# Later TensorE parts of routing and layer norm, and a separate semaphore for the bias loads, in a macaron block of MoE, attention and MoE

**Profiler page.** One profiled execution on the slowest core, in us unless ns is written; L12 is line 12 of the kernel. 1 busy time (PEld: TensorE's weight loads), 2 busy tenths in 40 slices (PEclk: granted clock), 3 DMA queues, 4 the chain that ended last, 5 costly groups with the idle time before them and its releaser, 6 DMA issues.

```text
span 615.7 us, 11892 instructions
## 1 busy us (share of the span) xinstructions
PE 531.8 (86%) x3497; PEld 450.1 (73%) x3497; DVE 358.6 (58%) x1423; ACT 343.8 (56%) x1040; POOL 292.1 (47%) x291
## 2 busy tenths in 40 slices
PE   2568897996999899789999798998798979999992
PEld 2467786875867789667879667888577868987991
DVE  4578857665534764654754746655646574445463
ACT  3134564763655677335677255874255757887730
POOL 1068642178877410277510377500677027747254
PEclk9978998997999999979899899999799999999996
DMA  8911220523331220311220322223112124364243
GB/s 233 313 59 48 91 70 24 155 70 102 94 84 52 70 83 2 81 48 52 75 81 2 87 54 66 67 64 78 31 52 69 59 83 135 85 188 122 75 127 92
DMA packets 76557, 52.69 MB, mean 86 GB/s; under 512 B 5968, under 2 KB 72400, under 8 KB 76496
## 3 DMA queue, kind: packets, MB, share of 16 engines
q1 hardware_dynamic: 68304, 35.14, 20.0%
q0 software_dynamic: 8192, 16.79, 9.3%
HBM read 26.35 MB, written 25.56 MB: 84 GB/s over the span
## 4 chain that ended last, share of the span: by engine, by line
PE 61%; DVE 13%; issue 9%; POOL 7%; DMA 5%; ACT 3%; SPq 1%; POOLq 0%; ACTq 0%; DVEq 0%
PE ps L931 13%; PE ps L787 7%; PE ps L788 6%; PE ps L789 6%; PE ps L975 5%; PE ps L952 5%; POOL gath L601 5%; PE ps L999 4%; PE ps L987 3%; PE ps L947 3%; POOL slots L579 3%; PE ps L856 2%; DMA xs<-slots 2%; DVE tiles_f L1157 2%; PE ps L813 2%
## 5 line engine op out<-in xcount | busy, mean ns | idle before, releaser
L714 ACT ACTIVATE silu<-ps 128x256 f32<-128x256 f32 x248 | 95.9, 387 | 118.1 <-PE ps L789 117.1
L601 POOL DMA_INDIRECT gath<-slot_out,slot x128 | 122.7, 959 | 78.9 <-issue 58.6
L579 POOL DMA_INDIRECT slots<-xg,slot x128 | 127.1, 993 | 45.6 <-issue 37.8
L931 PEld LDWEIGHTS ps<-weights_out,hidT 128*128 128x128 f32 x736 | 109.5, 194 | 22.5 <-issue 9.5
L931 PE MATMUL ps<-weights_out,hidT 128*128 x736 | 117.2, 283 | 1.1 <-DVE x L1238 0.6
L590 POOL TENSOR_TENSOR xg<-ln,gate 128x1024 f32<-128x1024 f32 x16 | 30.0, 1895 | 171.2 <-DVE gate L1147 147.8
L787 PE MATMUL ps<-weights,rowsT_hi 128*128 x184 | 92.4, 502 | 11.0 <-DVE rowsT_lo L1033 10.6
L1230 DVE TENSOR_TENSOR hid<-silu,ps 128x256 f32<-128x256 f32 x184 | 76.9, 418 | 42.6 <-ACT silu L714 41.3
L1033 DVE TENSOR_TENSOR rowsT_lo<-ps,rowsT_hi 128x128 fp32r<-128x128 f32 x184 | 53.2, 289 | 74.1 <-ACT rowsT_hi L736 73.3
L734 ACT COPY hidT<-ps 128x256 f32<-128x256 f32 x184 | 69.0, 375 | 24.3 <-PE ps L952 19.1
L952 PE MATMUL ps<-ident,hid 128*128 128x128 f32 x368 | 71.9, 278 | 4.4 <-DVE hid L1230 4.4
(11 more groups left out here) (117 smaller groups left out, 971.2 us busy)
## 6 DMA issues: line engine op xcount, KB each, us to landing
xs<-slots SPq DMA_DIRECT2D x40, 256.0 KB
slot_out<-yb SPq DMA_DIRECT2D x8, 768.0 KB, 4.5
slot_out<-yb SPq DMA_DIRECT2D x8, 704.0 KB, 4.5
x<-in_L_attn_x SPq DMA_DIRECT2D x4, 512.0 KB, 6.5
slots<-yb SPq DMA_DIRECT2D x4, 512.0 KB, 6.5
slots<-xg,slot POOLq DMA_INDIRECT x128
gath<-slot_out,slot POOLq DMA_INDIRECT x128, 2.5
out<-x SPq DMA_DIRECT2D x8, 256.0 KB
```

Source lines behind the costliest of these rows:

```text
L579: nc.gpsimd.indirect_dma_start(out=slots_d[u % 2][:, :], out_offset=bass.IndirectOffsetOnAxis(ap=slots[u % 3][:, k, t:t + 1], axis=0), in_ ...
L601: nc.gpsimd.indirect_dma_start(out=gath[:, u % 2, t, k, :], out_offset=None, in_=y_d[u % 2][:, :], in_offset=bass.IndirectOffsetOnAxis(ap= ...
L714: nc.scalar.activation(silu[:, i % 2, :], ps[:, MID_BANK + i % 2, 0:F], ACT.Silu).then_inc(silu_done, 1)
L931: last = nc.tensor.matmul(ps_y, hidden_of(g, c), out_weights_of(g, c), start=c == 0, stop=c == FC - 1)
```

**Timings so far.**

| | before |
|---|---|
| median of 3 runs | 619.62 us (618.4 to 621.14) |
| profiled execution, time | 617.47 us |
| profiled execution, span | 615.7 us |
| TensorE (PE) busy | 531.8 us, 86% |
| TensorE weight load (PEld) busy | 450.1 us, 73% |
| VectorE (DVE) busy | 358.6 us, 58% |
| ScalarE (ACT) busy | 343.8 us, 56% |
| GpSimd (POOL) busy | 292.1 us, 47% |
| TensorE clock granted, mean | 0.95 |
| chain that ended last, on TensorE | 61% |
| the same, on DVE / issue / POOL / DMA | 13% / 9% / 7% / 5% |

**Task.**

```python
def ffn(x):                                  # x: 4096 x 128, already layer-normed
    topv, topi = top_k(x @ router, 2)
    gates = sigmoid(masked_to_topk)          # zero for experts that weren't chosen
    routed_in = x[None] * gates[:, :, None]
    h = silu(routed_in @ w_in[e]) * (routed_in @ w_swiglu[e])
    out = sum over e of h @ w_out[e]
    shared = (silu(x @ w_in_sh.T) * (x @ w_swiglu_sh.T)) @ w_out_sh.T
    return shared + out

x = x + 0.5 * ffn(layernorm(x))
x = x + attention(layernorm(x))              # qkv = x @ W_qkv.T + b_qkv, causal, one head of 128
x = x + 0.5 * ffn(layernorm(x))
```

**Patch.** The places of TensorE's parts, and of what follows from them on the other engines, are moved later by two to six slots: "transpose", "high", "low", "score" up to "gate_inv" by 2 (half a tile), "gate_silu" by 2, "rank", "count", "count_up" and all parts behind them by 6. The two bias loads count on a semaphore of their own, so that the setup of TensorE waits for four loads and not for six. The Q bias is scaled beside the first part of the expert weights, and ScalarE waits for that before its first addition of the bias.

```diff
--- before.py
+++ after.py
@@ -80,15 +80,15 @@
               + [(6, "variance", 0), (7, "halve", 0), (8, "seed", 0)]
               + [(9 + n, "newton", n) for n in range(9)] + [(18, "mean", 0)]
               + [(20 + 2 * t, "ln", t) for t in range(T)]
-              + [(30 + 8 * h, "transpose", h) for h in range(2)] + [(33 + 8 * h, "high", h) for h in range(2)])
-LOW_PARTS = [(36 + 8 * h, "low", h) for h in range(2)]
-ROUTE_ONLY = [(40, "score", 0), (41, "score", 1), (48, "score", 2), (49, "score", 3), (52, "score_hi", 0),
-              (53, "score_add", 0), (54, "top", 0), (55, "top", 1), (56, "top_at", 0), (57, "top_at", 1),
-              (58, "expert", 0), (59, "onehot", 0), (60, "member", 0), (61, "gate_fix", 0), (62, "gate_in", 0),
-              (63, "gate_inv", 0), (62, "rank", 0), (63, "count", 0), (64, "gate_silu", 0),
-              (66, "count_up", 0), (67, "gate", 0), (68, "tiles", 0), (69, "tiles_f", 0), (70, "ends", 0),
-              (71, "starts", 0), (72, "start_slots", 0), (73, "slot_rank", 0), (74, "picked", 0), (75, "slot_sum", 0),
-              (76, "slots", 0), (77, "owner_cmp", 0), (78, "owner_sum", 0), (79, "owner", 0)]
+              + [(32 + 8 * h, "transpose", h) for h in range(2)] + [(35 + 8 * h, "high", h) for h in range(2)])
+LOW_PARTS = [(38 + 8 * h, "low", h) for h in range(2)]
+ROUTE_ONLY = [(42, "score", 0), (43, "score", 1), (50, "score", 2), (51, "score", 3), (54, "score_hi", 0),
+              (55, "score_add", 0), (56, "top", 0), (57, "top", 1), (58, "top_at", 0), (59, "top_at", 1),
+              (60, "expert", 0), (61, "onehot", 0), (62, "member", 0), (63, "gate_fix", 0), (64, "gate_in", 0),
+              (65, "gate_inv", 0), (68, "rank", 0), (69, "count", 0), (66, "gate_silu", 0),
+              (72, "count_up", 0), (73, "gate", 0), (74, "tiles", 0), (75, "tiles_f", 0), (76, "ends", 0),
+              (77, "starts", 0), (78, "start_slots", 0), (79, "slot_rank", 0), (80, "picked", 0), (81, "slot_sum", 0),
+              (82, "slots", 0), (83, "owner_cmp", 0), (84, "owner_sum", 0), (85, "owner", 0)]
 ATTN_IN_ONLY = ([(45 + 5 * c, "qk", c) for c in range(4)] + [(48 + 5 * c, "qk_out", c) for c in range(4)]
                 + [(64 + 2 * c, "v", c) for c in range(4)] + [(68 + 4 * c, "v_out", c) for c in range(2)])
 PARTS = {ROUTE: sorted(NORM_PARTS + LOW_PARTS + ROUTE_ONLY, key=lambda p: p[0]),
@@ -338,7 +338,7 @@
 
 
         x_in = [sem(f"x_in{b}") for b in range(UNITS)]
-        router_in, small_in, experts_in = sem("router_in"), sem("small_in"), sem("experts_in")
+        router_in, small_in, biases_in, experts_in = sem("router_in"), sem("small_in"), sem("biases_in"), sem("experts_in")
         zeros_set, pool_chain, consts = sem("zeros_set"), sem("pool_chain"), sem("consts")
         zeroed = [sem("zeroed0"), sem("zeroed1")]
         router_hi, router_lo = sem("router_hi"), sem("router_lo")
@@ -363,7 +363,7 @@
         out_stored = sem("out_stored")
         attT_done, qk_ps, qk_done = sem("attT_done"), sem("qk_ps"), sem("qk_done")
         v_ps, v_done = sem("v_ps"), sem("v_done")
-        bias_added = sem("bias_added")
+        bias_added, bias_scaled = sem("bias_added"), sem("bias_scaled")
         s_ps, nbias_done, prob_done = sem("s_ps"), sem("nbias_done"), sem("prob_done")
         pT_ps, pT_done = sem("pT_ps"), sem("pT_done")
         o_ps, o_done = sem("o_ps"), sem("o_done")
@@ -517,9 +517,9 @@
             sp.dma_start(raw_small[:, 6 * D:9 * D].rearrange("p (c d) -> p c d", d=D),
                          wqkv_d.rearrange("(c p) d -> p c d", p=P)).then_inc(small_in, 16)
             with nc.allow_non_contiguous_dma(reason="one bias per partition"):
-                sp.dma_start(bias_qk[:], bqkv_d[0:2 * D].rearrange("(c p) -> p c", p=P)).then_inc(small_in, 16)
+                sp.dma_start(bias_qk[:], bqkv_d[0:2 * D].rearrange("(c p) -> p c", p=P)).then_inc(biases_in, 16)
             sp.dma_start(bias_v[:], bqkv_d[2 * D:3 * D].rearrange("(a d) -> a d", a=1).to_broadcast([P, D])
-                         ).then_inc(small_in, 16)
+                         ).then_inc(biases_in, 16)
             def load_x(b):
                 sp.dma_start(x[:, b * T:(b + 1) * T, :], x_tiles[:, b * T:(b + 1) * T, :]).then_inc(x_in[b], 16)
 
@@ -605,7 +605,7 @@
 
             def add_bias(b):
 
-                pool.wait_ge(small_in, 16 * 6)
+                pool.wait_ge(biases_in, 16 * 2)
                 for done in (ln_even, ln_odd):
                     pool.wait_ge(done, T // 2 * (NORMS.index((ATTN_IN, b)) + 1))
                 to = x[:, b * T:(b + 1) * T, :]
@@ -698,6 +698,8 @@
             def attn_in_part(b, what, k):
                 norm_part(ATTN_IN, b, what, k)
                 if what == "qk_out":
+                    if k == 0:
+                        act.wait_ge(bias_scaled, 1)
                     act.wait_ge(qk_ps, 4 * b + k + 1)
                     nc.scalar.activation(qkT[:, k // 2, half(k % 2)], ps[:, qk_bank(k), :], ACT.Identity,
                                          bias=bias_qk[:, k // 2:k // 2 + 1]).then_inc(qk_done, 1)
@@ -795,7 +797,7 @@
 
             def setup():
                 pe.wait_ge(consts, 1)
-                pe.wait_ge(small_in, 16 * 6)
+                pe.wait_ge(small_in, 16 * 4)
                 for j in range(SMALL):
                     last = nc.tensor.transpose(ps[:, j // 4, (j % 4) * P:(j % 4 + 1) * P],
                                                raw_small[:, j * P:(j + 1) * P], ident[:])
@@ -1034,10 +1036,12 @@
 
             def setup_low():
                 dve.wait_ge(small_hi, 1)
-                low(mid_part(E, MID_LO), small_mid, mid_part(E, MID_HI))
-                nc.vector.tensor_scalar(bias_qk[:, 0:1], bias_qk[:, 0:1], SCALE, None, ALU.mult).then_inc(small_lo, 1)
+                low(mid_part(E, MID_LO), small_mid, mid_part(E, MID_HI)).then_inc(small_lo, 1)
 
             def weights_part(e):
+                if e == 0:
+                    dve.wait_ge(biases_in, 16 * 2)
+                    nc.vector.tensor_scalar(bias_qk[:, 0:1], bias_qk[:, 0:1], SCALE, None, ALU.mult).then_inc(bias_scaled, 1)
                 dve.wait_ge(experts_hi, e + 1)
                 low(mid_part(e, MID_LO), raw_mid_of(e), mid_part(e, MID_HI)).then_inc(experts_lo, 1)
```

**Estimate beforehand.** The prediction took TensorE, busy for 86% of the span, to bound the kernel. It summed 619.6 - 2.2 (start) - 4 (rank) + 1.2 (attention boundaries) = 614.6 us, with 8 in 10 for 609 to 619.5 us.

**Effect.** New time over old: 0.9894, so faster.

The kernel takes 612.0 us (median of 7 runs, 607.77 to 614.21), the kernel before beside it 618.4 us (median of 7, 614.95 to 621.14). The ratio is 0.9894, with a 95% interval of 0.9861 to 0.9927: the change is faster by 1.1%.

A forecast was written before the change was run, and what follows sets the result against it.

The forecast's parts named there:

- the start: Start of the kernel: weight turns no longer wait for the bias_v load and begin 2.4 us earlier; 2.2 us gained.
- rank: Rank products' waits for member, 8.9 us in all: about 6 us go, a third is lost again, 4 us stay.
- the boundaries of attention: Attention's start in three middle runs: the first row maximum waits behind POOL's scaling block; 0.4 us each, 1.2 us lost.

The follow-up runs named there:

- the places together: New table of parts, with the waits for six loads and the Q bias scaling as before, against the kernel before: 612.83 us against 618.91, ratio 0.9911.

**Why the total was right and the steps were not.**

The forecast was 614.6 us with 609 to 619.5, 5.0 us off the kernel before, and 0.64 for faster by over 0.5%; measured were 612.0 us beside 618.4, 6.4 us off, and a ratio of 0.9894. The total held, in part by luck. The sum had three terms, 2.2 us from the start, 4 us from rank, and 1.2 us against, and left out the term that turned out the largest, 7.1 us in the trace. Two terms that came out worse took most of it back: by tile 20 the start had become a lag of 1.1 us, and the boundaries of attention cost 3.25 us.

**The step that failed** is the one not taken: the half tile for the turning of the normalized rows and for the router products had no term in the sum, though the diff moves them. This is the main cause of the measured outcome. With these parts alone moved by two slots the kernel took 608.94 us beside 618.06 (ratio 0.9842), and in the trace the seven stretches in which rows are turned and scored were 7.11 us shorter, against 7.13 us with the whole change. With the rest of the chain moved by half a tile and these parts left in place, the time was 621.29 us beside 618.06, and those stretches were the same to 0.2 us. The reason is late starts of TensorE behind a DVE part that has just ended. Between tiles 20 and 31 there were three: before, the transposes started 0.10 us after the DVE's last normalizing had ended and the router products 0.06 us after lnT_lo, 0.3 to 0.7 us late each and 1.4 us in all; that stretch got 1.49 us shorter. Over the seven stretches such late starts come to about 5.7 of the 7.1 us (my estimate, from the starts of neighbouring rows); the remaining 1.4 us have no cause shown. The forecast went by the list of waits but passed over its rows for these two lines, 2.8 us named "issue" and 1.1 us for lnT_lo (3.9 us before, 1.2 us after), and nearly half of the 5.7 us has no row at all: of the 1.4 us between tiles 20 and 31 one piece of 0.49 us is printed.

**Rank, forecast at 4 us.** The waits for member went from 8.9 to 2.2 us, so that part of the step came true. Moving rank and what follows by one tile in the kernel before, and nothing else, gave 614.71 us beside 618.91, that is 4.2 us. In the three stretches with the rank products (tiles 31 to 42, 50 to 62, 180 to 188) the whole change gained 4.65 us, of which some 2.8 remain when the granted clock, higher there than before, is allowed for (my estimate, at 0.55 us for each microsecond lost to the lower level). But the outcome doesn't hang on it: with the bias loads on their own semaphore and everything half a tile later, so that rank kept its old distance to member, these waits grew to 13.6 us and the kernel still took 612.51 us beside 618.91 (0.9909, the whole change has 0.9894 with intervals that overlap). In the traces the whole change gains 0.7 us on that kernel in the stretches with rank and 0.7 us at the boundaries of attention, and has lost 1.5 us to it by tile 20: there it is 1.1 us behind the kernel before, and that kernel 0.4 us ahead.

**The start, forecast at 2.2 us.** Mechanism right, worth too large. The transposes of the weights started at 7.11 us and not 9.27, and the first router product at 17.94 and not 20.75. The bias part alone gave a ratio of 0.9973, that is 1.7 us (0.4 to 3.0), but its trace keeps 0.74 us by tile 20: the DVE's cast there took 4.07 us beside POOL's scaling (0.92 before), and TensorE waited 3.71 us behind it for the DVE's sum into x (0.81 before). In the whole change a lead of 2.2 us at tile 14 became a lag of 1.1 us at tile 20. TensorE waited 3.09 us for the loaded slots at 61.86 us (1.25 us before), and the granted clock was low around that wait: 0.74 from 50 to 70 us, a mix of the two levels of 2.4 and 1.2 GHz, where the kernel before had 0.91.

**The boundaries of attention, forecast at 1.2 us against.** The move of POOL's scaling to the start of attention came as told. The timeline after the change at the first of the three:

```profile
253.53 3.75 POOL L590 TENSOR_TENSOR xg<-ln,gate 128x1024 f32<-128x1024 f32 x2 [36.02 <-DVE gate L1151]
253.56 1.88 DVE L1161 CAST tiles_f<-tiles_i 128x8 f32<-128x8 int32 x1
255.48 1.82 DVE L1164 TENSOR_TENSOR_SCAN tiles_end<-ones_e,tiles_f 128x8 f32<-128x8 f32 x1
...
259.09 1.19 PE L977 MATMUL ps<-qkT 128*128 128x256 f32 x2 [4.89 <-DVE slot L1204]
259.67 0.27 DVE L1254 TENSOR_REDUCE nbias<-ps 128x1 f32<-128x128 f32 x1
```

The DVE's cast and scan take 3.7 us beside POOL's 3.75, and TensorE stands for 4.89 us. Not all of this wait is new: over the three stretches at these boundaries TensorE's waits for the DVE's sums into x fell from 10.7 to 3.6 us and those for member from 2.5 us to nothing, so that all its waits there rose from 19.4 to 24.1 us, by 4.7 and not by 14.7 us. The stretches cost 3.25 us in all, not 1.2. But the block is not shown to be their whole cause: with turning and router products moved alone there is no such wait and they still cost 1.77 us. The granted clock is a cause as near at hand: in these three stretches that kernel lost 3.4 us more to the lower level than the kernel before, the whole change 1.7 us (worked out from the granted clock in the traces). Around the first boundary the same view of the kernel before, after, and with turning alone (span, us, busy of TensorE, of its weight loads, of DVE, ScalarE and POOL, then the granted clock, DMA share and GB/s):

```profile
170.00:290.00 120.00, 109.94 (x722) 88.53 (x720) 63.96 (x240) 67.89 (x188) 57.51 (x57) 0.97 0.21 59
```

```profile
170.00:290.00 120.00, 107.94 (x699) 87.99 (x698) 67.05 (x244) 68.80 (x191) 59.60 (x59) 0.94 0.21 58
```

```profile
170.00:290.00 120.00, 109.98 (x706) 89.26 (x705) 64.89 (x242) 68.68 (x191) 58.44 (x58) 0.94 0.20 57
```

0.94 against 0.97 over 120 us is about 3.6 us of full clock less (my estimate from these three rows). What makes the clock fall in one kernel and not in the other was not tried.

**What stays open.** The parts don't add up. Turning alone 0.9842, chain half a tile on 1.0052, the later rank 0.993 and the bias loads 0.9973 multiply to 0.9797, and the whole change has 0.9894. The turning alone is faster than the places together (0.9911, 0.9882 to 0.994; the intervals don't meet): by these ratios the later chain costs about 4 us behind it, while rank and what follows, moved one tile on in the old kernel, gained 4.2 us. How much of the 4 us is the chain's own is not shown, since turning alone was timed on another chip, beside the kernel before there, and three of its four runs had a mean granted clock of 0.955 to 0.960, the places together 0.940 to 0.952. The first 20 tiles (4.06 us behind with the chain alone, 2.1 behind with the places alone) and attention's boundaries are where the traces show it; no run took them one by one.

**What to carry to other kernels.**

Where every engine walks one list in order, a TensorE part placed right behind a DVE part of the same chain paid a few tenths of a microsecond each time here, and the list of waits showed only about half of it: compare the starts of neighbouring TensorE rows with the usual step in a plain tile. Moving a chain later as a block mixed gains and losses here; move the parts that wait, leave the ones that others need, and time them apart. Here half of the table's shift, alone, was worth 1.6% and the whole table 0.9%.

**What the runs showed of the hardware.**

Some small DVE operations beside a POOL operation on large tensors end only when POOL's does. The cast of eight values per partition took 1.88 us beside POOL's scaling at 253.56 us, 4.07 us with the bias loads moved alone, where it lasted until both of POOL's instructions were over, and 0.17 us with no such operation of POOL beside it:

```profile
135.56 0.17 DVE L1161 CAST tiles_f<-tiles_i 128x8 f32<-128x8 int32 x1
```

Not every DVE operation is held up. In the kernel before, the product of silu and an input in PSUM (L1230) took its usual 0.42 us at 59.81 us, inside POOL's 59.14 to 62.89 us. The timeline after the change around 60 us:

```profile
59.37 3.74 POOL L590 TENSOR_TENSOR xg<-ln,gate 128x1024 f32<-128x1024 f32 x2 [1.55 <-DVE gate L1151]
59.40 1.89 DVE L1158 TENSOR_SCALAR tiles_i<-count_i 128x8 int32<-128x8 int32 x1
...
61.86 0.48 PE L949 MATMUL ps<-ident,xs 128*128 128x128 f32 x1 [3.09 <-DMA xs<-slots]
```

A shift of eight values is held for 1.89 us in the same way (0.17 us elsewhere). The bracket of the last row is the wait for the slots told above. The Trainium skill, "SBUF — State Buffer", section "SBUF: two separate sides", says that GpSimd shares a pair of ports with those DVE operations that run in a two-port mode or have two inputs in SBUF, and that the one that starts first holds the pair for its whole instruction while the other is blocked. The scan has two inputs in SBUF; for it the trace agrees (1.82 us at 255.48 us, 0.17 us at 135.76 us, and POOL's two instructions make 3.75 us). The cast has one input, and whether it ran in a two-port mode no run here shows; its 1.88 us fit the same rule. In the row of 4.07 us it starts 0.27 us ahead of POOL (56.56 and 56.83 us) and is still the one that waits, through both instructions, which differs from the rule as stated; why is not shown.
